# Row-tiled attention: guard maxima by single heads in three banks, four heads scored in one stretch

## What was changed

The guard banks become three single ones and the score banks four. A guard is one head's 402 keys in one bank, reduced by an instruction of its own, so a step has 32 of them instead of 16 pairs; consecutive guards are of different heads. A period scores all its four heads in one stretch, then makes two guards, then multiplies both chunks of the period before with the values, then makes the remaining two or three guards. The rings and ScalarE's order follow. In layer order and everything outside of `attention` nothing is changed.

```diff
@@ -40,7 +40,7 @@
 PERIODS = 7
 UNITS = J * PERIODS
 PROBS = 12
-SBANKS, GPAIRS = 3, 2
+SBANKS, GBANKS = 4, 3
 RUN = 2 * -(-L // 8)
 RUNS = [i * (L - RUN) // 3 for i in range(4)]
 STEPS = B * G
@@ -48,13 +48,12 @@
 BQ_OUT, ROWS_OUT = 16 * 3 * 4, 16 * (6 + 2)
 assert all(b - a <= RUN for a, b in zip(RUNS, RUNS[1:])) and RUNS[-1] + RUN == L and RUN % 2 == 0
 
-GUARD_SHARE = [2, 3, 2, 3, 2, 2, 2]
+GUARD_SHARE = [5, 5, 4, 5, 5, 4, 4]
 TURN = PERIODS - 2
 AHEAD = sum(GUARD_SHARE[TURN:])
+GUARDS = J * QT * len(RUNS)
 PIECES = [0, 1, 3, 4]
-GUARD_HALF = [0, 1, 0, 1, 0, 1, 0, 1, 0, 0, 1, 0, 1, 1, 0, 1]
-GUARDS = len(GUARD_HALF)
-assert sum(GUARD_SHARE) == GUARDS == J // 2 * QT * len(RUNS) and sum(GUARD_HALF) * 2 == GUARDS
+assert sum(GUARD_SHARE) == GUARDS
 
 
 def guards_in(s, i):
@@ -70,9 +69,7 @@
 def guard_place(k):
 
 
-    half = GUARD_HALF[k]
-    n = GUARD_HALF[:k].count(half)
-    return half, n % len(RUNS), n // len(RUNS)
+    return k % J, k // J % len(RUNS), k // J // len(RUNS)
 
 
 def side_items(s, i):
@@ -102,12 +99,6 @@
 FIRST_SIDE = ["K0", "K1", "K2", "K3", "Q0", "Q1", "V0", "V1", "V2", "V3"]
 
 
-def next_scores(s, i):
-
-
-    return (s, i + 1) if i < PERIODS - 1 else (s + 1, 0)
-
-
 def rings():
 
 
@@ -119,20 +110,15 @@
     guard[0, "R"] = len(guard)
     for k in range(AHEAD):
         guard[1, k] = len(guard)
-    for h in (0, 1):
-        score[0, h] = len(score)
     for s in range(STEPS):
         for i in range(PERIODS):
-            for h in (2, 3):
+            for h in range(J):
                 score[s, J * i + h] = len(score)
             to, first, past = guards_in(s, i)
             for k in range(first, past) if to < STEPS else ():
                 guard[to, k] = len(guard)
             if i == TURN and s + 1 < STEPS:
                 guard[s + 1, "R"] = len(guard)
-            s2, i2 = next_scores(s, i)
-            for h in (0, 1) if s2 < STEPS else ():
-                score[s2, J * i2 + h] = len(score)
             for name in side_items(s, i):
                 score[s, name] = len(score)
             for name in late_items(s, i):
@@ -425,7 +411,7 @@
         attT = sb("attT", [P, S])
 
         score_ps = [psum(f"score{i}", [P, 512]) for i in range(SBANKS)]
-        guard_ps = [psum(f"guard{i}", [P, 1024]) for i in range(GPAIRS)]
+        guard_ps = [psum(f"guard{i}", [P, 512]) for i in range(GBANKS)]
         o_ps = psum("o_ps", [P, 512])
 
         w_in, ctx_in, stack_out = sem("w_in"), sem("ctx_in"), sem("stack_out")
@@ -448,7 +434,7 @@
             return slice(32 * r, 32 * r + 32)
 
         def bank(n):
-            return guard_ps[n % GPAIRS]
+            return guard_ps[n % GBANKS]
 
         def last_score(s):
 
@@ -511,8 +497,8 @@
                 return score_ps[n % SBANKS]
 
             def guard_bank(n):
-                if n >= GPAIRS:
-                    pe.wait_ge(guard_taken, n - GPAIRS + 1)
+                if n >= GBANKS:
+                    pe.wait_ge(guard_taken, n - GBANKS + 1)
                 return bank(n)
 
             def keys_or_values(name, b, n):
@@ -566,14 +552,11 @@
                 if k == 0:
                     pe.wait_ge(kst_in[g], 16 * b + 16)
                     pe.wait_ge(qg_ready, s + 1)
-                half, run, q = guard_place(k)
+                r, run, q = guard_place(k)
                 n = GUARD_RING[s, k]
                 ps = guard_bank(n)
-                for a in range(2):
-                    rows = head(2 * half + a)
-                    last = nc.tensor.matmul(ps[:, 512 * a:512 * a + RUN], qg[s % 2][rows, q * P:(q + 1) * P],
-                                            kst[g][rows, RUNS[run]:RUNS[run] + RUN], start=True, stop=True)
-                last.then_inc(guard_filled, 1)
+                nc.tensor.matmul(ps[:, 0:RUN], qg[s % 2][head(r), q * P:(q + 1) * P],
+                                 kst[g][head(r), RUNS[run]:RUNS[run] + RUN], start=True, stop=True).then_inc(guard_filled, 1)
 
             def scores(s, i, first):
 
@@ -591,23 +574,20 @@
                         if c == chunks[-1]:
                             done.then_inc(score_filled, 1)
 
-            def values(s, i, half):
+            def values(s, i):
                 g = s % G
-                chunks = range(2 * i, min(2 * i + 2, KC))
-                if half == 0 and i == 0:
+                if i == 0:
                     pe.wait_ge(vx_ready, s + 1)
                     if s > 0:
                         pe.wait_ge(o_taken, s)
-                if half == 0:
-                    pe.wait_ge(score_taken, SCORE_RING[s, J * i + J - 1] + 1)
-                for c in chunks[half:half + 1]:
+                pe.wait_ge(score_taken, SCORE_RING[s, J * i + J - 1] + 1)
+                for c in range(2 * i, min(2 * i + 2, KC)):
                     rows = chunk_rows(c)
                     for j in range(J):
                         place = (s * UNITS + J * i + j) % PROBS
                         last = nc.tensor.matmul(o_ps[32 * j:32 * j + 32, 0:S], vx[0:rows, g * J + j, c, :],
                                                 probs[place][0:rows, c % 2, :], start=c == 0, stop=c == KC - 1)
-                    if c == chunks[-1]:
-                        last.then_inc(pv_done, 1)
+                last.then_inc(pv_done, 1)
 
             pe.wait_ge(w_in, LOADS * 16)
             for name in FIRST_SIDE:
@@ -622,25 +602,21 @@
             turn_max(0, GUARD_RING[0, "R"])
             for k in range(AHEAD):
                 guard(1, k)
-            scores(0, 0, 0)
             for s in range(STEPS):
                 b, g = divmod(s, G)
                 for i in range(PERIODS):
                     to, first, past = guards_in(s, i)
                     ks = list(range(first, past)) if to < STEPS else []
+                    scores(s, i, 0)
                     scores(s, i, 2)
-                    for k in ks[0:1]:
+                    for k in ks[0:2]:
                         guard(to, k)
-                    s1, i1 = (s, i - 1) if i > 0 else (s - 1, PERIODS - 1)
-                    if s1 >= 0:
-                        values(s1, i1, 0)
-                    s2, i2 = next_scores(s, i)
-                    if s2 < STEPS:
-                        scores(s2, i2, 0)
-                    for k in ks[1:2]:
+                    if i > 0:
+                        values(s, i - 1)
+                    elif s > 0:
+                        values(s - 1, PERIODS - 1)
+                    for k in ks[2:4]:
                         guard(to, k)
-                    if s1 >= 0:
-                        values(s1, i1, 1)
                     for name in side_items(s, i):
                         n = SCORE_RING[s, name]
                         if name == "Q":
@@ -649,7 +625,7 @@
                             turn_att(b - 1, n)
                         else:
                             keys_or_values(name, b + 1, n)
-                    for k in ks[2:]:
+                    for k in ks[4:]:
                         guard(to, k)
                     if i == TURN and s + 1 < STEPS:
                         turn_max(s + 1, GUARD_RING[s + 1, "R"])
@@ -658,7 +634,7 @@
                             turn_output(s - 1, GUARD_RING[s, "T"])
                         else:
                             project_out(b - 1, GUARD_RING[s, "WO"])
-            values(STEPS - 1, PERIODS - 1, 0)
+            values(STEPS - 1, PERIODS - 1)
             turn_output(STEPS - 1, GUARD_RING[STEPS, "T"])
             turn_att(B - 1, SCORE_RING[STEPS, "AT"])
             project_out(B - 1, GUARD_RING[STEPS, "WO"])
@@ -725,16 +701,11 @@
                     take_values(int(name[1]), 0, n)
                 else:
                     take_queries(int(name[1]), n)
-            for h in (0, 1):
-                exponentials(0, 0, h)
             for s in range(STEPS):
                 b = s // G
                 for i in range(PERIODS):
-                    for h in (2, 3):
+                    for h in range(J):
                         exponentials(s, i, h)
-                    s2, i2 = next_scores(s, i)
-                    for h in (0, 1) if s2 < STEPS else ():
-                        exponentials(s2, i2, h)
                     if i == 0 and s > 0:
                         take_output(s - 1)
                     for name in side_items(s, i):
@@ -753,13 +724,12 @@
         @block.vector
         def _(dve):
             def reduce(s, k):
-                half, run, q = guard_place(k)
+                r, run, q = guard_place(k)
                 n = GUARD_RING[s, k]
                 if k == 0 and s > 0:
                     dve.wait_ge(max_ready, s)
                 dve.wait_ge(guard_filled, n + 1)
-                nc.vector.tensor_reduce(partmax[:, q, 2 * half:2 * half + 2, run], bank(n)[:, :].rearrange("p (a w) -> p a w", a=2)[:, :, 0:RUN],
-                                        axis=AX.X, op=ALU.max).then_inc(guard_taken, 1)
```

(1 more changed line is left out.)

## The program it belongs to

```python
x = x + _L0_xcond_ref(_layernorm(x, axis=-1), ctx_1024, ctx_1024, condB_tau[:, None], fside_BxS2_0, ...)
...
q = _split_heads(query @ Wq.T + bq)
k = _split_heads(key @ Wk.T + bk)
v = _split_heads(value @ Wv.T + bv)
scores = jnp.einsum('bhqd,bhkd->bhqk', q, k)
scores = scores * tau[:, :, None, None] + delta[:, None, None, :]
scores = scores / jnp.sqrt(jnp.asarray(DK, scores.dtype))
p_attn = jax.nn.softmax(scores, axis=-1)
x = jnp.einsum('bhqk,bhkd->bhqd', p_attn, v)
x = x.transpose(0, 2, 1, 3).reshape(query.shape[0], -1, H * DK)
return x @ Wo.T + bo
```

## Baseline

| | |
|---|---|
| median of 3 runs | 3279.81 us (3271.66 to 3293.34) |
| the profiled execution, its own time | 3263.96 us |
| its span | 3262.2 us |
| mean granted TensorE clock | 0.877 |
| TensorE matmuls busy | 2777.9 us, 85% |
| TensorE weight loads busy | 1535.5 us, 47% |
| VectorE busy | 2369.5 us, 73% |
| ScalarE busy | 2019.7 us, 62% |
| GpSimd busy | 694.6 us, 21% |

### Its profile

One profiled execution on the slowest core, in us unless ns is written; L12 is line 12 of the kernel. 1 busy time (PEld: TensorE's weight loads), 2 busy tenths in 40 slices (PEclk: granted clock), 3 DMA queues, 4 the chain that ended last, 5 costly groups with the idle time before them and its releaser, 6 DMA issues. The chain is left out here.

```text
span 3262.2 us, 60779 instructions
## 1 busy us (share of the span) xinstructions
PE 2777.9 (85%) x22767; PEld 1535.5 (47%) x22770; DVE 2369.5 (73%) x3332; ACT 2019.7 (62%) x4011; POOL 694.6 (21%) x599
## 2 busy tenths in 40 slices
PE   1899999994499999998689966759599999999398
PEld 1444444442244444443467744535344444444266
DVE  2788878875588888886566656756588888885587
ACT  1578778874278778787345532225377877877254
POOL 2122222210322222220321112314312222220132
PEclk9899989985599999998799978968789999997599
DMA  5322222200222222220200011100222222220100
GB/s 142 111 82 91 79 76 92 72 12 7 97 75 89 79 85 83 82 72 2 66 13 1 1 45 59 60 30 2 97 72 82 82 82 82 82 72 11 41 1 13
DMA packets 56017, 197.52 MB, mean 61 GB/s; under 512 B 6901, under 2 KB 26237, under 8 KB 55733
## 3 DMA queue, kind: packets, MB, share of 16 engines
q1 hardware_dynamic: 55732, 193.73, 18.2%
HBM read 127.09 MB, written 66.63 MB: 59 GB/s over the span
## 5 line engine op out<-in xcount | busy, mean ns | idle before, releaser
L761 DVE TENSOR_REDUCE L_partmax<-L_guard 128x2 f32<-128x804 f32 x1536 | 1480.4, 994 | 316.8 <-PE L_guard L574 284.5
L715 ACT ACTIVATE L_probs<-L_score 128x512 f32<-128x512 f32 (+1 forms) x2688 | 1364.1, 565 | 395.9 <-PE L_score L589 387.2
L607 PE MATMUL L_o_ps<-L_probs,L_vx 128*32 128x256 f32 (+1 forms) x9984 | 858.1, 418 | 15.9 <-issue 15.6
L589 PE MATMUL L_score<-L_qs,L_kst 32*128 32x256 f32 (+1 forms) x4992 | 778.0, 348 | 15.2 <-ACT L_probs L715 15.2
L574 PE MATMUL L_guard<-L_kst,L_qg 32*128 32x402 f32 x3072 | 694.3, 470 | 55.8 <-DMA L_kst<-key_stacks 41.7
L589 PEld LDWEIGHTS L_score<-L_qs,L_kst 32*128 32x128 f32 (+1 forms) x4992 | 490.9, 191 | 474.8 <-ACT L_probs L715 206.5
L574 PEld LDWEIGHTS L_guard<-L_kst,L_qg 32*128 32x128 f32 x3072 | 293.8, 195 | 194.6 <-DVE L_partmax L761 84.0
L607 PEld LDWEIGHTS L_o_ps<-L_probs,L_vx 128*32 128x32 f32 (+1 forms) x9984 | 205.0, 111 | 236.5 <-issue 137.2
L1459 ACT ACTIVATE e_gated<-e_g_ps 128x512 f32<-128x512 f32 x224 | 133.9, 598 | 262.2 <-PE e_g_ps L1371 261.9
L860 POOL CAST L_tqh<-L_tq 128x256 fp32r<-128x256 f32 x96 | 38.8, 405 | 1184.3 <-ACT L_tq L693 1183.9
L1526 DVE TENSOR_TENSOR e_hid<-e_gated,e_l_ps 128x512 f32<-128x512 f32 x224 | 154.2, 688 | 150.9 <-PE e_l_ps L1371 143.7
(11 more groups left out here) (335 smaller groups left out, 3257.4 us busy)
## 6 DMA issues: line engine op xcount, KB each, us to landing
L_kst<-key_stacks SPq DMA_DIRECT2D x96, 800.5 KB, 4.4
key_stacks<-L_khigh SPq DMA_DIRECT2D x48, 800.5 KB, 6.3
L_ctxT<-in_ctxT SPq DMA_DIRECT2D x24, 800.5 KB, 4.6
key_stacks<-L_klow SPq DMA_DIRECT2D x24, 800.5 KB, 7.5
w_ctxT<-in_ctxT SPq DMA_DIRECT2D x8, 800.5 KB, 6.5
e_w_stage<-in_L_experts SPq DMA_DIRECT2D x8, 768.0 KB, 4.3
w_ctxn<-in_ctx SPq DMA_DIRECT2D x8, 768.0 KB
key_stacks<-ones_line SPq DMA_DIRECT2D x6, 800.5 KB
```

The lines of the kernel that those rows point to most:

```text
L589: done = nc.tensor.matmul(ps[0:chunk_rows(c), (c - 2 * i) * S:(c - 2 * i + 1) * S], kst[s % G][rows, keys(c)], qs[s % 2][rows, :], start=T ...
L607: last = nc.tensor.matmul(o_ps[32 * j:32 * j + 32, 0:S], vx[0:rows, g * J + j, c, :], probs[place][0:rows, c % 2, :], start=c == 0, stop=c ...
L715: nc.scalar.activation(probs[unit % PROBS][0:rows, :, :].rearrange("p c q -> p (c q)")[:, 0:wide], score_ps[n % SBANKS][0:rows, 0:wide], A ...
L761: nc.vector.tensor_reduce(partmax[:, q, 2 * half:2 * half + 2, run], bank(n)[:, :].rearrange("p (a w) -> p a w", a=2)[:, :, 0:RUN], axis=A ...
```

## Timing with the edit

Run time went up by 9.1%.

| | before | after |
|---|---|---|
| median of 3 runs | 3279.81 us | 3599.12 us (3558.67 to 3644.86) |
| ratio to before | | 1.091, 95% interval 1.074 to 1.108 |
| the profiled execution, its own time / span | 3263.96 / 3262.2 us | 3558.67 / 3556.9 us |
| mean granted TensorE clock | 0.877 | 0.851 |
| TensorE matmuls busy | 2777.9 us | 3010.6 us |

What follows compares the result with a forecast made beforehand. The prediction took VectorE to become the limit at full clock, in place of TensorE. Its extra 60 to 250 us over 672 periods, much of it given back, left 40 us net on 3280: 3320 us, between 3170 and 3440.

Steps and rivals of the forecast that it cites:

- Merging two bursts of values: Attention periods with two chunks: one burst saves 0.25 us of a 0.41 us gap; 576 merges cut TensorE's work about 144 us.
- A single reduction costs 0.51 to 0.575 us: VectorE's guard reductions: 402 columns cost 0.51 to 0.575 us; 3072 instead of 1536 add 137 to 240 us.
- VectorE becomes the limit wherever the clock is full: Attention periods: VectorE needs 2.32 to 2.6 us, TensorE roughly 2.0 after; TensorE waits for a guard bank before the values.
- Extra per period 0.09 to 0.37 us: Over 672 attention periods 60 to 250 us more; VectorE's catching up gives back much, leaving 40 us net.
- The way to the other side: Attention: VectorE absorbs extra work in idle gaps (56 of 400 us), TensorE keeps 144 us: 3140 us; chance of faster 0.29.

## Afterwards

### Why the prediction had the side right and the size wrong

The main cause: TensorE has to wait for VectorE to empty guard banks, in turn with VectorE waiting for TensorE to fill them. With three single banks and all value work in one burst, the values, the fill of the next guard, two reductions and the last guard follow one another, 2.97 us in a period that took 2.60 before. In a whole plain step at full clock (one group of four heads, seven periods, no key or value products beside them) the weight loads of the guards waited 6.2 us for VectorE instead of 0.6, and the step took 20.2 us instead of 17.8. VectorE was busy 17.2 us of it (16.3 before), so neither engine was saturated.

Four runs show it. Cutting the reductions from 402 to 64 columns, with the order and the number of instructions kept, took the changed kernel from 3599 to 3209 us; the same cut in the kernel before is worth only 115 us. So with short reductions in both kernels the change costs 55 us instead of 319: by the medians 264 us hang on the time that VectorE takes over a guard. Taking one of the three banks away, with all work kept, lengthened two periods at full clock from 2.97 to 3.53 us on average, by about one reduction. And the split of the guards alone, with the same reductions and bank counts but the old order of TensorE's work, cost 126 us (3397, against 3271 before on that chip), so the extra instructions on VectorE aren't enough for the 319.

In the profiled executions, between the first and the last of VectorE's joins of the maxima (one a step) in the three layers, the change cost 313 us. Of these 211 are there at full clock: four steps, a batch, take 86.5 instead of 77.4 us. Of these 9.1 us, 6.3 go when the reductions are short in both kernels; 2.8 stay and are the price of the new order with its bank counts. The other 102 us come with the clock: 553 us instead of 265 passed at the lower level.

The prediction had 3320 us, between 3170 and 3440: 40 us more than before. Its steps, one by one:

- *Merging two bursts of values saves 0.25 us, 144 us in all.* This term was mis-sized, down to its sign. A gap after values is still there (0.41 us without a weight load ahead of the guards), once per period instead of twice. But with short reductions in both kernels the merged order gains only 0.2 to 0.7 us in a plain step, where six merges were to save 1.5, and loses 2.3 in the step with key products and 1.3 in that with value products. A period with a key product takes 3.90 instead of 3.54 us there: the key product holds one of the four score banks, and the last scores of the four-head stretch wait 0.37 us for ScalarE to take it. How much of the loss this wait makes wasn't measured apart. Net the new order costs 55 us. The Trainium skill, TensorEngine Tiling (Array Packing), Key Properties, says that a change of tiling mode drains TensorE; the 0.41 us gap, at the change from value to guard products, agrees.
- *A single reduction costs 0.51 to 0.575 us, and 3072 of them 137 to 240 us more than the pairs.* The first is right: 0.570 alone, five in 2.51 back to back. The second came out below its range: VectorE's busy time grew by 104 us (2369.5 to 2473.0).
- *VectorE becomes the limit wherever the clock is full; TensorE waits in front of the values.* The place of the wait was right. The limit wasn't VectorE's throughput, which left it idle for 3.0 of the 20.2 us of a plain step. The 2.32 to 2.6 us of VectorE work were set against 2.23 us of TensorE, but that is a short period: a plain step's mean was 2.54 (17.8 / 7), into which VectorE's measured 17.2 us a step, 2.46 a period, would have fitted.
- *Extra per period 0.09 to 0.37 us, of which VectorE's catching up in side products and slower passages leaves 40 us net.* This is the step that failed. It took a period as the larger of two engines' work, with a credit for slack elsewhere. But when the values end the banks are empty, VectorE idles 0.46 us until the next guard is filled, and nothing is left to catch up on. At full clock plain steps lost 0.34 us a period on average, steps with products 1.7 and 2.6 us each, 211 us together. That 0.34 lies near the 0.37 is luck, since the 0.37 came from the short period.
- *The clock* wasn't in the sum at all, though it was 0.91 in one window before the change and 0.98 in the next. It gave a third of the loss: 102 of 313 us.
- *The way to the other side, 3140 us: VectorE absorbs its extra work in idle time, and TensorE keeps its gain.* The idle time was there and even grew (in front of the reductions from 317 to 576 us), but it lay in waits for TensorE.

What part the merged burst has by itself is only partly shown. At full clock the split alone costs 3.5 us a batch, the four-head stretch 3.8 on top of it, and merging the values another 1.8. In plain steps the merge costs 1.4 us each (20.2 instead of 18.8), as the loop has it; in steps with products it gives back 0.5 to 0.6. In time this doesn't add up: with the value chunks apart again and the four heads still in one stretch the kernel was slower still (3768), since the clock stood at the lower level for 1277 us.

What stays open is why the clock falls as it does. In the kernels whose guards wait more it was mostly lower, and with short reductions only 238 us passed at the lower level. The Trainium skill, TensorE: Matmul & The Clock Gate, A second HAM failure mode: psum-queue depth-cycling, tells of a kernel whose short idle moments between groups of matmuls, as it cycles through PSUM banks, made the clock swing between its two levels. The changed kernel with two guard banks in place of three agrees, with 2171 of 3025 us at the lower level. The one with the value chunks apart agrees less: it fell from full clock after TensorE's records had been busy 1.85 of 2 us. No run here separates the two.

### What to carry to other kernels

When bank counts and the order of a producer change together, follow one bank round: fill, wait of the consumer, release, and the work that stands behind the producer's next wait. A loop like that sets the period even when every engine's work, summed, fits below it. A long burst on the producer is hidden only by as many filled banks as the consumer needs to outlast both the burst and the first refill. Here two filled banks, about 1.0 us of reductions, stood against a burst of 1.0 us and a refill of 0.47. This rule is argued from the timeline; no run had enough banks to test it.

### What the runs showed that was not expected

- The clock can swallow an improvement: issuing the two value chunks apart again shortened plain steps from 20.2 to 18.8 us at full clock (a batch from 86.5 to 84.7) and lengthened the kernel from 3599 to 3768 us, at a granted clock of 0.76 instead of 0.85.
- The falls of the clock last very differently. Before the change most made a step 1 to 4 us longer (clocks of 0.91, 0.83 or 0.76 over the step); after it two or three steps in a row (26.3, 30.1 and 34.4 us, clocks of 0.65, 0.50, 0.57) lay at or near the lower level.
- Two executions of the changed kernel at 0.851 and 0.837 took 3559 and 3599 us: the one with the lower clock took longer.
